# Two first loads change queues, one norm moves ahead of the other batch's statistics, and the opening filler matmuls go from 20 to 14

## The diff under test

The rest of `own` is issued first on ScalarE's queue, and the first layer's weights second on SyncE's. VectorE normalises batch element 0 before it takes the statistics of element 1, and normalises element 1 behind element 0's `hT`. The opening matmuls on zeros are 14 and 4 in place of 20 and 4.

```diff
 def sync_program(sp, m, s, a):
     sp.dma_start(m.own[:, 0:P], a.own[:, 0:P]).then_inc(s.tokens_in, 16)
-    sp.dma_start(m.own[:, P:], a.own[:, P:]).then_inc(s.own_in, 16)
+    sp.dma_start(m.w_layer[:, 0, :], a.w_layer[:, 0, :]).then_inc(s.w_first_in, 16)
     sp.wait_ge(s.own_in, 16)
...
     dve.bn_aggr(m.mv[0][:, :], m.x_stats[0][:, :]).then_inc(s.x_aggr_done, 1)
-    dve.wait_ge(s.own_in, 16)
-    dve.bn_stats(m.x_stats[1][:, 0:6], m.xin[:, 1, :]).then_inc(s.x_stats_done[1], 1)
-    dve.wait_ge(s.x_stats_done[1], 1)
-    dve.bn_aggr(m.mv[1][:, :], m.x_stats[1][:, :]).then_inc(s.x_aggr_done, 1)
...
     norm(0, 0)
-    norm(1, 0)
+    dve.wait_ge(s.own_in, 16)
+    dve.bn_stats(m.x_stats[1][:, 0:6], m.xin[:, 1, :]).then_inc(s.x_stats_done[1], 1)
+    dve.wait_ge(s.x_stats_done[1], 1)
+    dve.bn_aggr(m.mv[1][:, :], m.x_stats[1][:, :]).then_inc(s.x_aggr_done, 1)
     for k, first, second in half_steps():
...
         if first[1] < DEPTH:
             features(*first)
+        if k == 0:
+            norm(1, 0)
         if second:
             weighted_queries(*second)
...
-    act.dma_start(m.w_layer[:, 0, :], a.w_layer[:, 0, :]).then_inc(s.w_first_in, 16)
+    act.dma_start(m.own[:, P:], a.own[:, P:]).then_inc(s.own_in, 16)
     act.dma_start(m.b_out[:, :], a.b_out).then_inc(s.b_out_in, 16)
...
     pe.wait_ge(s.fill_set, 1)
-    keep_warm(1, 1, 20)
+    keep_warm(1, 1, 14)
     pe.wait_ge(s.tokens_in, 16)
     keep_warm(1, 1, 4)
```

## The program it belongs to

```python
for l in range(6):                                  # x: (16, 128, 128) float32
    h = layernorm(x, gamma[l], beta[l])
    q, k, v = split(h @ w_qkv[l], 3)
    q = softmax(q, axis=1); k = softmax(k, axis=2)
    context = einsum('bic,bjc->bij', k, v)
    x = einsum('bic,bij->bjc', q, context) @ w_out[l] + b_out[l] + x
x = layernorm(x + attention_layers)                 # then decoder block, second feed-forward
```

## The kernel as it stood

| | before |
|---|---|
| time, median of 3 runs | 106.85 us (106.8 to 107.25) |
| profiled execution, its own time | 106.72 us |
| its span, slowest core | 104.9 us |
| spans of cores 0 to 7 | 104.7, 104.0, 104.9, 104.3, 103.9, 104.2, 104.8, 104.9 us |
| TensorE busy, share of the span | 84.5 us, 81% |
| VectorE, ScalarE, GpSimd busy | 60.7, 62.5, 33.6 us |
| first token load, issue to landing | 3.0 us (64 KB) |
| rest of `own`, issue to landing | 3.2 us (80 KB) |
| first weights, issue to landing | 3.3 us (256 KB) |

### Profiler output for the unedited kernel

The page is one execution under the profiler, slowest core; times in us unless marked ns, Lnnn a source line. Parts: engine busy times, 40 slices in busy tenths (PEclk is TensorE's granted clock), DMA queues, the critical chain, the costliest instruction groups (busy, mean ns, idle before and its releaser), DMA issues.

```text
span 104.9 us, 1966 instructions; the slowest of 8 cores (103.9 to 104.9 us)
## 1 busy us (share of the span) xinstructions
PE 84.5 (81%) x645; PEld 62.2 (59%) x647; DVE 60.7 (58%) x210; ACT 62.5 (60%) x220; POOL 33.6 (32%) x89
## 2 busy tenths in 40 slices
PE   5998988898888988895888976978796789798810
PEld 3786767576675766664367434725634569496710
DVE  1434766667657666566196268549629806427572
ACT  3606654866658654572089459869959974454510
POOL 6580623463134523653400002302300402642610
PEclk9999999999999999999999999999999999999995
DMA  1398999610000000000000000000000000000001
GB/s 35 123 241 142 338 265 254 234 37 3 0 0 0 0 0 0 6 0 0 0 0 0 6 0 0 3 0 3 0 6 0 0 0 0 0 6 0 0 0 50
DMA packets 1894, 4.60 MB, mean 44 GB/s; under 512 B 214, under 2 KB 860, under 8 KB 1884
## 3 DMA queue, kind: packets, MB, share of 16 engines
q1 hardware_dynamic: 1728, 4.21, 14.4%
q10 hardware_dynamic: 156, 0.27, 0.7%
HBM read 4.34 MB, written 0.13 MB: 43 GB/s over the span
## 4 chain that ended last, share of the span: by engine, by line
PE 57%; DVE 21%; ACT 11%; issue 5%; POOL 3%; DVEq 0%; POOLq 0%
PE psum L806 17%; PE psum L803 8%; PE psum L811 7%; ACT ek L632 5%; PE psum L850 5%; PE psum L955 4%; PE psum L974 4%; DVE hT L422 4%; DVE nkmax L427 3%; ACT prob L727 3%; PE psum L983 3%; POOL rstd L349 3%; PE psum L1018 3%; DVE stats L496 2%; PE psum L961 2%
## 5 line engine op out<-in xcount | busy, mean ns | idle before, releaser
L727 ACT ACTIVATE prob<-psum,negmax 128x128 f32<-128x128 f32 x64 | 17.3, 398 | 4.7 <-DVE negmax L511 4.5
L349 POOL TENSOR_TENSOR rstd<-mv,minus_half 128x1 f32<-128x1 f32 x9 | 5.0, 552 | 34.0 <-DVE mv L498 34.0
L511 DVE TENSOR_REDUCE negmax<-psum 128x4 f32<-128x512 f32 x16 | 10.3, 678 | 9.3 <-PE psum L955 9.3
L811 PE MATMUL psum<-fill 128*128 128x256 bf16 x73 | 12.3, 327 | 1.2 <-DVE fill L386 1.2
L275 POOL TENSOR_TENSOR rstd<-var,minus_half 128x1 f32<-128x1 f32 x12 | 6.6, 550 | 17.6 <-DVE var L407 17.6
L632 ACT ACTIVATE ek<-psum,nkmax 128x128 f32<-128x128 f32 x12 | 4.4, 368 | 12.4 <-DVE nkmax L427 12.4
L961 PE MATMUL psum<-ident,prob 128*128 128x128 f32 x64 | 9.9, 278 | 1.2 <-ACT prob L727 1.1
L811 PEld LDWEIGHTS psum<-fill 128*128 128x128 bf16 x73 | 8.5, 118 | 4.0 <-DVE fill L386 1.2
L961 PEld LDWEIGHTS psum<-ident,prob 128*128 128x128 f32 x64 | 7.2, 141 | 2.7 <-ACT prob L727 2.7
L422 DVE TENSOR_SCALAR hT<-psum,own 128x128 f32<-128x128 f32 x12 | 4.9, 410 | 6.2 <-PE psum L803 6.2
L806 PE MATMUL psum<-w_layer,hT 128*128 128x128 f32 x24 | 5.8, 322 | 2.8 <-DVE hT L422 2.8
(11 more groups left out here) (132 smaller groups left out, 196.8 us busy)
## 6 DMA issues: line engine op xcount, KB each, us to landing
w<-in_w SPq DMA_DIRECT2D x2, 512.0 KB, 14.2
row<-in_rows SPq DMA_DIRECT2D x1, 896.0 KB, 12.6
w_layer<-in_w_layer SPq DMA_DIRECT2D x1, 768.0 KB, 9.4
w_layer<-in_w_layer SPq DMA_DIRECT2D x2, 256.0 KB, 3.5
w_att<-in_w_att SPq DMA_DIRECT2D x1, 512.0 KB, 10.6
w_layer<-in_w_layer ACTq DMA_DIRECT2D x1, 256.0 KB, 3.3
context<-in_context SPq DMA_DIRECT2D x1, 128.0 KB, 4.0
out<-result SPq DMA_DIRECT2D x2, 64.0 KB, 1.6
```

The lines of the kernel that those rows point to most:

```text
L349: pool.tensor_tensor(m.rstd2[b][:, :], m.mv[b][:, 1:2], m.minus_half[:, :], ALU.pow).then_inc(s.rstd2_done[b], 1)
L511: dve.tensor_reduce(m.negmax[b][:, HS * r:HS * r + HS], m.banks[b][:, r, :].rearrange("p (j n) -> p j n", j=HS), AX.X, ALU.max, negate=Tru ...
L727: last = act.activation(m.prob[b][:, h, :], m.banks[b][:, r, P * j:P * j + P], ACT.Exp, bias=m.negmax[b][:, h:h + 1])
L811: pe.matmul(m.banks[b][:, bank, 2 * P:], m.fill[:, 0:P], m.fill[:, 0:2 * P], start=True, stop=True)
```

## Forecast, written ahead of the run

The opening was taken as the bound, the rest as a rigid shift: the slowest core's first key maximum near 7.2 us instead of 7.9, 0.6 to 0.7 us less, giving 106.25 us, range 105.8 to 107.0.

## Timing with the edit

New time over old: 0.9962, so close to no change.

| | before | after |
|---|---|---|
| time, median of 22 runs each | 106.90 us | 106.31 us |
| ratio of the times, 95% interval | | 0.9962 (0.9944 to 0.998) |
| profiled execution | 106.72 us | 106.22 us |
| its span, slowest core | 104.9 us | 104.4 us |
| spans of cores 0 to 7 | 104.7, 104.0, 104.9, 104.3, 103.9, 104.2, 104.8, 104.9 | 104.4, 103.5, 104.4, 104.0, 103.8, 104.0, 104.2, 104.2 us |

The kernel is 0.4% faster by the ratio and 0.55% by the medians. The two differ because the times after have two groups: 16 executions lie at 106.08 to 106.51 us (mean 106.27), and five at 107.17 to 107.54, each with one or two cores at 105.4 to 105.7 us while the others are at 103.4 to 104.6. One execution at 109.22 us, with one core at 107.4, is left out of the ratio.

What follows compares the result with a forecast made beforehand.

Steps and rivals of the forecast that it cites:

- everything behind it would follow unchanged: After the first key maximum: the rest of the kernel shifts rigidly, 97.0 to 97.1 us on cores 1, 2 and 7.
- The forecast end of 18 fillers: Opening, TensorE at core 2's pace: six fillers fewer end about 1.3 us earlier, at 5.2, before the tile is ready.
- The loss on core 2: Opening of core 2: 24 fillers hold TensorE until 6.49 us, the tile ready at 5.45; about 1 us lost.
- The norm ahead of the second statistics: Opening of core 7, VectorE: tile ready at 5.6 us instead of about 6.1; key maximum not before about 7.2.
- they are still in time: Opening, first weights second in their queue: in time if they land as late as core 7's rest did, 5.3 us.
- The forecast's other outcome: Opening and first half steps: with 18 fillers some core's clock may rise later, giving 107.4 us; slower had chance 0.10.

## Afterwards

### Why the prediction was right, and where it missed

The forecast was 106.25 us, 0.6 us less than before, because the slowest core's first key maximum would start near 7.2 us instead of 7.9 and everything behind it would follow unchanged. Measured were 106.31 us (median; before 106.90), a maximum at 7.36 us on the slowest core, and 97.0 us behind it as before. By the ratio, in which the long executions count, the gain is 0.4% and smaller than forecast.

- **Main cause of the gain: six fillers fewer together with the norm's new place; neither was enough alone.** Before, two things held the opening until nearly the same moment. On core 2, whose TensorE ran slowest, 24 matmuls on zeros held the transpose until 6.28 us though the tile was ready at 5.45. On core 7 the transpose had started at 6.22, but the second batch's norm, late with its part of `own`, stood ahead of `hT` on VectorE, so that `hT` began only at 6.84. From the timelines of before, core 2, then core 7:

```profile
6.28 0.42 PE L803 MATMUL psum<-ident,xn 128*128 128x128 f32 x1
...
6.22 0.30 PE L803 MATMUL psum<-ident,xn 128*128 128x128 f32 x1
6.52 0.40 DVE L413 TENSOR_SCALAR xn<-own,mv,rstd 128x128 f32<-128x128 f32 x1 [0.45 <-POOL rstd L310]
6.84 0.40 DVE L422 TENSOR_SCALAR hT<-psum,own 128x128 f32<-128x128 f32 x1
```

With fillers and norm order changed and the loads on their old queues, the kernel took 106.24 us, ratio 0.9947. With 20 opening fillers put back in the changed kernel it took 106.63, ratio 0.9992; with the fillers cut alone 107.04, ratio 0.9999, though four of those ten executions took 105.99 to 106.42. The forecast end of 18 fillers, 5.2 us, was met (1.19 + 4.02), and the transpose now starts at 4.7 to 5.8 us on all eight cores. The loss on core 2 was forecast as about 1 us; the transpose started 0.83 us behind the tile.

- **The norm ahead of the second statistics** was forecast to free a core whose `own` lands late, and did: on core 7 the maximum moved from 7.82 to 7.13 us (7.2 forecast, with the second batch's norm right in front of it, ending at 7.16). In the old order with 14 fillers a traced core with a late `own` and a fast TensorE still had its maximum at 7.86. The new order may also make long executions rarer: with the filler cut alone, six of ten executions had a core at 105.2 us or more (the kernel before beside it: one of 25), with the cut and the new order two of ten with the old loads, and six of 26 with the whole change. These counts are small. That they follow from the pause of TensorE that the old order makes (0.74 and 0.84 us on two late cores) is not shown: another core of the same execution paused for 1.05 us and was fast.
- **The step that missed: "they are still in time"**, said of the first weights in second place, on the assumption that they land by 5.3 us. They landed at 5.9 to 6.2 us on three cores, TensorE waited up to 0.91 us for them, and six fillers behind that wait came late as well: the slowest maximum was at 7.36 us where cores not held by the weights had 7.13 at most. On that slowest core part of it was pace: its six fillers took 1.11 us, against 0.82 on cores with the fast pace. The loads' new queues gave nothing back for it that can be told from zero: with the old queues the kernel took 106.24 us, 0.56 us under the kernel before by the means without long executions; with the new ones, on another chip, 0.61. Their two effects may cancel: in the traces the first statistics, which wait for the tokens, began at 3.34 us in the mean with the new queues (32 cores of four executions) and at 3.63 with the old (24 cores of three); no run separates them. The Trainium skill, page "DMA: Bandwidth & Descriptors", section "Issuing engines are not separate DMA queues", says that loads issued by different engines run on the same 16 DMA engines. Beside it the runs show only that the change of queue moved the time by no more than they can tell, 0.05 us.
- **The forecast's other outcome came in some executions.** It gave 107.4 us for the case that TensorE's clock rises later on some core. Five of 21 executions took 107.17 to 107.54 us, with a core at 105.4 to 105.7, and they pull the ratio up to 0.9962. (The other 16 have a mean of 106.27 us; the kernel before without its seven executions above 107.1 has 106.80, so that the usual execution gained 0.53 us.) What such a core does was traced with fewer fillers: with 6 opening fillers it works its first half steps at 1.2 GHz (fillers 0.21 us apart), and the stretch from transpose to key maximum takes 2.19 us instead of 1.33. With 6 every execution had several such cores and took 108.7 to 109.2 us; in the changed kernel with 20 none of ten had a core above 105.0. No long execution of the change itself was traced, so for those five the cause is inferred from the same core times. Nor are the cores known of the seven executions of the kernel before at 107.13 to 107.50, so that 20 fillers always prevent a late clock is not shown.

So part of the gain was given back: with fewer fillers the slow core is no longer held, and, as far as the core times tell, the clock of some core rises late in more executions.

### What to carry to other kernels

Matmuls that only keep TensorE awake have two prices: too many stand in front of the real work, too few let the clock rise late. Here the first was about 0.5 us (106.63 us with 20 opening fillers in the changed kernel, 106.1 in the executions with 14 that had no late core); the second struck some executions at 14 opening fillers, by about 1 us, and all at 6, by 2.2 us against the kernel before. Choose their number by the times and core spans of many executions, not by one trace or a median, and look at the slowest core in each. When a load moves behind another, look at what stands behind the wait for it in program order: here six idle fillers became part of the path.

### What the runs showed of the hardware that was not expected

The granted clock in the profile doesn't show the slow start. Busy time by stretch for core 4 of the kernel with six fillers; columns: stretch, its length, busy us (instructions) of TensorE matmuls, weight loads, VectorE, ScalarE, GpSimd, then granted clock, DMA share and GB/s.

```profile
6.00:7.00 1.00, 1.00 (x7) 0.78 (x5) 0.67 (x2) 0.00 (x0) 1.00 (x3) 1.00 0.87 268
13.00:14.00 1.00, 1.00 (x7) 1.00 (x7) 0.70 (x4) 0.57 (x3) 0.00 (x0) 1.00 1.14 373
```

It reads 1.00 in both, while fillers of 256 columns start 0.21 us apart at 6 us (1.2 GHz) and a transpose at 13.74 us still takes 0.42 us. Where TensorE is fast, six fillers take 0.82 us and four 0.60, so they are 0.11 us apart (2.4 GHz), and a transpose takes 0.27. The pace of equal matmuls tells the clock here, the column doesn't.

When the pace rises differs from core to core in one execution: the same 18 fillers took 3.43 us on core 2 of the changed kernel and 4.02 on cores 0, 1, 4, 5 and 6. The Trainium skill, page "TensorE: Matmul & The Clock Gate", Part 1 ("The HAM clock gate"), says that the gate's watching doesn't start with the kernel, so that the count of slow matmuls varies between runs of one kernel. The trace agrees as far as the cores of one execution show it, with these two numbers. The time is that of the slowest of the eight cores.

The same 256 KB of first weights, issued at 1.16 to 1.17 us, were in use from 4.37 us on core 4 and only from 6.20 us on core 2 of one execution, a spread of 1.8 us that a median landing time on the page doesn't show.
